# Placing VectorE's layer-norm operations and a reciprocal in other iterations of an attention and expert loop

### What is the reference?

```python
def _layernorm(x, axis=-1, eps=1e-05):
    m = jnp.mean(x, axis=axis, keepdims=True)
    v = jnp.var(x, axis=axis, keepdims=True)
    return (x - m) / jnp.sqrt(v + eps)
...
    routing_probs = jax.nn.sigmoid(x @ router_w + routing_bias)
    scores, indices = jax.lax.top_k(routing_probs, K)
    scores = scores / scores.sum(axis=-1, keepdims=True)
    combine_w = (jax.nn.one_hot(indices, E, dtype=x.dtype) * scores[..., None]).sum(axis=-2)
    h = jax.nn.silu(g) * u
    out_e = jnp.einsum('ebsi,eih->ebsh', h, routed_down)
    combined = jnp.einsum('ebsh,bse->bsh', out_e, combine_w)
...
    h = _L0_tok_ref(x, L0_tok_gamma, L0_tok_beta, L0_tok_w, L0_tok_b)
    h = h + _L0_attn_ref(_layernorm(h, axis=-1), L0_attn_w_qkv, L0_attn_w_out, L0_attn_b_out)
    h = h + _L0_ffn_ref(_layernorm(h, axis=-1), ...)
```

### Which lines change?

The VectorE part of the step has its `router_share` (a reciprocal) in iteration 3 and not in iteration 2, and GpSimd's multiplication by it is a function of its own, called four `low_hidden` later. The three `normalise_tile` of the next group, all at the end of iteration 4, are now in three places: tile 0 in iteration 4 ahead of the second `normalise_weights`, tile 1 at the end of iteration 4, tile 2 in iteration 5 ahead of the second `normalise_weights`. ScalarE's `rest_twice`, a copy that waits for all three tiles, goes from the start of iteration 5 to the start of iteration 6.

```diff
@@ ScalarE, step @@
                 for k in range(PH + 1):
-                    if nxt and k == 5:
+                    if nxt and k == PH:
                         rest_twice(g + 1, "x")
...
@@ VectorE, step @@
                     if ffn and k < PH:
                         hidden(g + -1, 2 * k)
-                    if k == 2 and (g.reg is not None or g.off > 0):
+                    if k == 3 and (g.reg is not None or g.off > 0):
                         router_share(g + -1)
+                    if nxt and k == 4:
+                        wait_to_normalise(g + 1, "x", "y", g + -1)
+                    if nxt and k in (4, 5):
+                        normalise_tile(h, "x", 2 * (k - 4))
                     if attn and k < PH:
                         normalise_weights(g, 2 * k + 1)
...
                     if nxt and k == 4:
-                        wait_to_normalise(g + 1, "x", "y", g + -1)
-                        normalise_tile(h, "x", 0)
                         normalise_tile(h, "x", 1)
-                        normalise_tile(h, "x", 2)
...
@@ GpSimd @@
                 q.tensor_tensor(den[:, :, 1], den[:, :, 0], keep[:, :, 2], ALU.add).then_inc(S["rkeep"], 1)
+
+            def router_weights(g):
                 wait(pool, S["rden_s"], g, 1, 1)
                 q.tensor_tensor(cw[:, :, :], keep[:, :, :], rden[:, :].unsqueeze(2).to_broadcast([TT, NT, E]),
                                 ALU.mult).then_inc(S["cws"], 1)
...
                     router_pick(g + -1)
                     for c in range(3, 7):
                         low_hidden(g + -1, c)
+                    router_weights(g + -1)
```

### What does the profiler show before the change?

One profiled execution on the slowest core, in us unless ns is written; L12 is line 12 of the kernel. 1 busy time (PEld: TensorE's weight loads), 2 busy tenths in 40 slices (PEclk: granted clock), 3 DMA queues, 4 the chain that ended last, 5 costly groups with the idle time before them and its releaser, 6 DMA issues.

```text
span 2313.4 us, 59543 instructions
## 1 busy us (share of the span) xinstructions
PE 2194.0 (95%) x18560; PEld 2075.0 (90%) x18560; DVE 1705.3 (74%) x5326; ACT 1322.1 (57%) x5147; POOL 797.3 (34%) x1189
## 2 busy tenths in 40 slices
PE   3699999999999999999999999999999999999997
PEld 3599999999999899999999999989999999999997
DVE  4477777777777777777777777777777777777765
ACT  2565555665555665555665555665555665555662
POOL 1433323333323333323333323333323333323322
PEclk9599999999999999999999999999999999999999
DMA  4211110011110011110011110011110011110000
GB/s 113 74 31 36 35 31 21 16 34 34 34 32 21 16 34 34 34 30 22 17 34 34 34 31 22 17 34 34 34 30 21 18 34 34 34 30 21 16 21 10
DMA packets 60803, 72.25 MB, mean 31 GB/s; under 512 B 14820, under 2 KB 46820, under 8 KB 60760
## 3 DMA queue, kind: packets, MB, share of 16 engines
q1 hardware_dynamic: 51544, 63.02, 10.2%
q0 software_dynamic: 9216, 8.69, 1.6%
HBM read 28.78 MB, written 8.55 MB: 16 GB/s over the span
## 4 chain that ended last, share of the span: by engine, by line
PE 55%; issue 13%; POOL 11%; DVE 10%; ACT 8%; DMA 2%; POOLq 0%; DVEq 0%; SPq 0%; ACTq 0%
PE ps L491 14%; PE ps L402 13%; PE ps L504 8%; PE ps L405 7%; ACT p L612 6%; PE ps L473 4%; POOL h L1085 4%; DVE nmx L828 3%; POOL h_lo L1143 3%; PE ps L450 2%; DVE xn L805 2%; PE ps L365 2%; PE ps L425 1%; PE ps L433 1%; ACT pT L619 1%
## 5 line engine op out<-in xcount | busy, mean ns | idle before, releaser
L1143 POOL TENSOR_TENSOR h_lo<-th,h_hi 128x348 fp32r<-128x348 f32 x384 | 366.0, 971 | 511.6 <-ACT h_hi L631 510.8
L612 ACT ACTIVATE p<-ps,nmx 87x87 f32<-87x87 f32 x1536 | 489.4, 337 | 43.4 <-DVE nmx L828 40.9
L473 PE MATMUL ps<-yT,w_hi 128*128 128x348 f32 x1536 | 494.3, 323 | 0.0
L473 PE MATMUL ps<-yT,w_rest 128*128 128x348 f32 x1536 | 369.2, 322 | 0.0
L491 PE MATMUL ps<-w_down,h_hi 128*116 128x384 f32 x1152 | 331.0, 343 | 0.0
L612 ACT ACTIVATION_READ_ACCUMULATOR p<-ps,nmx 87x1 f32 x1536 | 322.5, 210 | 0.0
L473 PE MATMUL ps<-yT,w_lo 128*128 128x348 f32 x768 | 278.8, 363 | 31.9 <-DVE th L850 29.8
L1085 POOL DMA_INDIRECT h<-in_x_dram,idx x96 | 126.4, 1317 | 478.7 <-issue 430.2
L473 PEld LDWEIGHTS ps<-yT,w_hi 128*128 128x128 f32 x1536 | 291.3, 190 | 0.0
L473 PEld LDWEIGHTS ps<-yT,w_rest 128*128 128x128 f32 x1536 | 268.9, 189 | 0.0
L491 PE MATMUL ps<-w_down,h_lo 128*116 128x256 f32 x1152 | 260.8, 281 | 0.0
(11 more groups left out here) (118 smaller groups left out, 4556.6 us busy)
## 6 DMA issues: line engine op xcount, KB each, us to landing
v<-vt SPq DMA_DIRECT2D x64, 240.0 KB
xt<-in_x_dram SPq DMA_DIRECT2D x32, 336.0 KB
v<-vt SPq DMA_DIRECT2D x64, 144.0 KB
out_dram<-acc SPq DMA_DIRECT2D x32, 252.0 KB
v<-vt SPq DMA_DIRECT2D x64, 48.0 KB
v<-vt SPq DMA_DIRECT2D x64, 39.0 KB
v<-vt SPq DMA_DIRECT2D x64, 30.0 KB
h<-in_x_dram,idx POOLq DMA_INDIRECT x96, 4.1
```

The source lines that it names most:

```text
L473: last = mm(dst, w[:, c0:c0 + 128], yT[:, xk, :], start=(k == 0), stop=(k == 4))
L612: af(p[:, u % 2, b, :], ps[0:KEEP, u % 2, b * KEEP:(b + 1) * KEEP], ACT.Exp, scale=-1.0, bias=nmx[:, u // 2 % 2, u % 2, b:b + 1], accum_ou ...
L1143: q.tensor_tensor(h_lo[:, c, :], th[:, c % 4, :], h_hi[:, c, :].bitcast(F32), ALU.subtract).then_inc(S["h_los"], 1)
```

### How fast was the old version?

| | before |
|---|---|
| time, median of 3 runs | 2313.56 us (2313.51 to 2313.69) |
| profiled execution: time, span | 2315.16 us, 2313.4 us |
| TensorE clock granted, mean | 0.987 of full speed |
| TensorE (PE) busy | 2194.0 us, 95% |
| VectorE (DVE) busy | 1705.3 us, 74% |
| ScalarE (ACT) busy | 1322.1 us, 57% |
| GpSimd (POOL) busy | 797.3 us, 34% |
| PE idle, ended by pT of ACT (L619), before L433 | 31.8 us, 36 times |
| PE idle, ended by th of DVE (L850), before L473 | 29.8 us, 62 times |
| DVE idle, ended by den of POOL (L1118), before L908 | 43.8 us, 30 times |

### What was expected?

TensorE bounds the kernel (95% busy). Losses of 0.61 + 0.18 + 1.39 = 2.18 us per step make 65 us at most in 30 full steps; less some 5 us, 2313.6 - 60 = 2254 us, range 2244 to 2280 us.

### Faster or slower?

New time over old: 0.9722, so faster.

The changed kernel takes 2248.97 us, median of 4 runs (2247.92 to 2250.85), beside 2313.62 us for the kernel before on the same chip. The ratio is 0.9722, with a 95% interval of 0.9707 to 0.9736. It is 64.65 us faster, or 2.15 us in each of the 30 full steps.

The account below looks back on a forecast made before the run.

Parts of the forecast that it names:

- The first wait, the router's sum: VectorE before the reciprocal in iteration 2: a 1.42 us wait, costing TensorE's first two intervals 0.61 + 0.18 us per step.
- The second wait, the layer norm: Three layer-norm operations in one 2.18 us block ahead of the next maxima: TensorE's third interval loses 1.39 us per step.
- ScalarE's copy: ScalarE waits for the last layer-norm operation before copying transposed weights; after the change its copy finds all three done.
- The step that was read incompletely: Layer-norm block: long because the third operation runs into GpSimd's low parts, ending about 1065.76 us; a usual one takes 374 ns.
- The place of tile 1: The one operation left in the block's place should start 0.13 us ahead of GpSimd's work and pass.
- The other way: Tile 1 starts just behind GpSimd's work and waits it out: most of 1.39 us stays, near 2290 us; no separate chance.
- The other two in short waits: The other two layer-norm operations fall into short waits for exponentials, when GpSimd is idle.
- the third loss: TensorE's third interval between weighings of values, 6.98 us against 5.59 us undisturbed: 1.39 us lost per step.
- The term that was off: Some 5 us taken off the 65 us, since iteration 3 gets the reciprocal besides its statistics and VectorE has little room.
- The way to a slower kernel: Two separate operations each wait about 1 us for GpSimd, iteration 3 becomes VectorE's bound: about 2325 us; slower chance 0.02.

### Why was the prediction right?

**The main cause.** TensorE set the pace, and in each of 30 steps it was held up by VectorE, which itself stood waiting for GpSimd in two places. The change took both waits away and removed no work. In the timeline of TensorE three intervals between weighings of values went from 6.20, 5.77 and 6.98 us to 5.58, 5.59 and 5.59 us, 2.19 us in a step; the measured gain is 64.65 us, 2.15 us in a step.

**The first wait, the router's sum.** The prediction gave 0.61 + 0.18 us of each step, about 24 us in 30 steps, to the 1.42 us that VectorE stood before the reciprocal of the sum. With the reciprocal alone moved the kernel took 2289.52 us beside 2315.72 us, 26.2 us less, and the first two intervals were 5.59 us. One iteration later the sum has long been there (GpSimd ended it at 957.83 us), and the reciprocal fills part of a wait for exponentials: it starts at 961.76 us right behind the hidden chunk, and the next reciprocal starts at 962.08 us.

**The second wait, the layer norm.** The prediction gave 1.39 us of each step, about 42 us, to a block of three layer-norm operations that took 2.18 us, and said that it was so long because the third waited for GpSimd's subtractions (the low parts of two hidden chunks). With only these operations and ScalarE's copy moved the kernel took 2275.96 us, 39.8 us less. That GpSimd was the cause, and not the amount of VectorE work, is shown by two kernels. With the block in its old place and GpSimd made to begin after it, the block took 0.95 us and the kernel 2253.61 us, where it was 2289.52 us without that wait. With all three operations together in a place where GpSimd is idle, the block took 0.95 us as well and the kernel 2250.29 us.

**The step that was read incompletely.** Not the third operation alone was caught, but the second as well. The instructions of line 805 in the kernel before, from 1064.2 to 1066 us (number; shortest, median and longest in ns; first and last start):

```profile
L805 DVE TENSOR_SCALAR xn<-h,lmv,lrs x2: 979/982/985, 1064.0 to 1064.9; 116x192 f32<-116x192 f32 x2
```

The first operation started 0.13 us ahead of GpSimd and took its 370 ns. The second started at 1063.98 us, 0.16 us behind GpSimd's first subtraction, took 979 ns and ended at 1064.96 us, just after that subtraction (1063.82 + 1.03 = 1064.85 us). The third took 985 ns and ended at 1065.87 us, just after the second subtraction (1065.76 us). So each waited for one subtraction, and the excess of the block, 2.18 - 0.95 = 1.23 us, is that of two operations. The forecast didn't depend on this, as it took the loss from TensorE's intervals and left one operation in that place.

The Trainium skill, page "SBUF — State Buffer", section "Who interferes with whom", names VectorE's `tensor_scalar`, the operation of this layer norm, among those that can enter a two-port mode, in which VectorE takes a port pair shared with GpSimd, and says: "Whoever issues first gets the shared pair for the whole instruction". The order of starts in the runs agrees: an operation 0.13 us ahead of GpSimd took its 0.37 us, and one 0.16 us behind took 0.98 us, until GpSimd's instruction had ended. That these ports are where the two meet is the account of the Trainium skill; the runs show that VectorE's operation waited for GpSimd's, and not by what.

**The place of tile 1.** The prediction said that the one operation left in the old place, at the end of iteration 4, would start 0.13 us ahead of GpSimd's work and pass. It starts at 968.48 us and GpSimd at 968.61 us. It could be told because both hang on the same exponentials of ScalarE: the distance was the same within 0.01 us with the reciprocal alone moved (1051.59 and 1051.71 us) and with the layer norm alone moved (1045.69 and 1045.82 us). The other way, a time near 2290 us with this operation caught, did not happen.

**The other two in short waits.** The prediction laid them in waits for exponentials. The last read of an exponential's sum on ScalarE lasts until 967.57 + 0.23 = 967.80 us, and VectorE's next reciprocal starts at 967.84 us: tile 0, from 967.52 us, delays nothing. So too with tile 2: it starts at 972.94 us, ScalarE's last read ends at 973.22 us and the next reciprocal starts at 973.25 us.

**ScalarE's copy.** The prediction named the copy, ahead of that of the transposed weights, beside the block as a part of the third loss. It was in the way, but gave nothing on its own: with the reciprocal moved and the copy late the kernel took 2290.05 us, as with the reciprocal alone. TensorE's wait for the transposed weights (0.48 us) went, and its wait for the hidden chunk grew from 0.42 to 1.11 us. These waits are from one step.

**The term that was off.** The prediction took 5 us off the 65 us, as iteration 3 gets the reciprocal besides its statistics and has little room. From one maximum to the next VectorE took 963.59 - 957.85 = 5.74 us there, a little over the 5.59 us of TensorE, but TensorE lists no wait in the whole step: the next iteration takes the 0.15 us up. This deduction should have been zero, and 2254 us was 5 us too high; 2313.6 - 65 = 2248.6 us would have met the 2248.97 us.

The way to a slower kernel, two of the separated operations caught by GpSimd, found no ground. The instructions of line 805 from 100 us to the end, before and then after, in the form of the row above:

```profile
L805 DVE TENSOR_SCALAR xn<-h,lmv,lrs x186: 366/374/997, 120.9 to 2269.8; 116x192 f32<-116x192 f32 x186
```

```profile
L805 DVE TENSOR_SCALAR xn<-h,lmv,lrs x187: 366/373/494, 100.9 to 2207.0; 116x192 f32<-116x192 f32 x187
```

The longest went from 997 to 494 ns, so after the change no layer-norm operation of a full step waited out a subtraction.

### What carries over to other kernels?

Where one short operation of VectorE takes two or three times its usual time and ends just when a GpSimd operation does, it isn't VectorE's work that is too much: move it by the few tenths of a microsecond that let it start first, put it where GpSimd is idle, or let GpSimd wait if nobody needs its result soon. An engine that waits in program order for another's result passes that wait to everything behind it, so a result that nobody needs soon is fetched one iteration later, in an existing gap. And when two waits of TensorE follow each other, go back to the one event that both hang on, since with only one of them taken away the other grows.

### What did the runs show that was not expected?

- The idle time listed understates the loss. PE's waits for th and pT fell by (29.8 - 4.0) + (31.8 - 14.9) = 42.7 us, but the span by 64.3 us; the other part shows as PE busy time, 2194.0 us before and 2173.3 us after, with the same 18560 matmuls. The distance between like operations gave the whole of it.
- Two operations of the block were caught, each by one of GpSimd's subtractions (0.98 us each instead of 0.37 us). In a timeline that merges the three into one line of 2.18 us this can't be seen; the durations of the single instructions show it.
- How little room is enough, and when it isn't: 0.13 us between the starts of VectorE's operation and GpSimd's held in the changed kernel. In its start-up, where the first group is prepared, one operation started 0.04 us ahead of GpSimd's by the record and was caught all the same; as times on GpSimd are rough, which of the two was first isn't sure there:

```profile
95.47 1.56 DVE L805 TENSOR_SCALAR xn<-h,lmv,lrs 116x192 f32<-116x192 f32 x1 [2.13 <-POOL lrs L1078]
```

```profile
95.51 1.40 POOL L1131 TENSOR_TENSOR w_down<-th,w_down 128x576 fp32r<-128x576 f32 x1
```

- The block of three could stand, 0.95 us long, in either of two places, and the interval of TensorE grew by 0.10 us or by nothing.
